# Two-layer model with routed experts: expert tiles of two sizes, one weight transfer a tile, other instruction orders

## The edit

Of a run's sorted rows, 12 tiles have 512 rows and 15 have 256 (`NFULL`, `NTILE`); the 12 whole tiles come first. The tables on VectorE give each tile its expert and its first row, whole tiles first. A half tile does each operation on 256 columns and scatters two pieces in place of four. All weights of an expert lie in one row of `wall`, and one transfer brings them into one of three buffers (`ew`), for each tile. The stage times of the scheduler are other numbers, half tiles have their own, `PULL` has a constant for each chain, and `links()` adds edges between successive tiles that count in a stage's rank. The part-filled blanks at the end of each expert's rows shrink from 512 to 256 rows.

```diff
+CH = C // 2
...
-SETS = [[0, 1, 2, 3], [4, 5, 6, 7]]
-NSETS = len(SETS)
-NQ = 2 * NSETS
-SET_OF = {b: h for h, bs in enumerate(SETS) for b in bs}
-REGION = [len(bs) * S + C for bs in SETS]
-ROWS_X = [E * r + (E - 1) * C for r in REGION]
-NTILE = [2 * len(bs) * S // C + E - 1 for bs in SETS]
+SETS = [[0, 1, 2, 3], [4, 5, 6, 7], [0, 1, 2, 3], [4, 5, 6, 7]]
+NSETS = 2
+NQ = len(SETS)
+SET_OF = [{b: q for q in qs for b in SETS[q]} for qs in (range(NSETS), range(NSETS, NQ))]
+REGION = [len(bs) * S + CH for bs in SETS]
+ROWS_X = [E * r + (E - 1) * CH for r in REGION]
+PAIRS = [2 * len(bs) * S for bs in SETS]
+NFULL = [(n // CH - E) // 2 for n in PAIRS]
+NTILE = [n // CH + E - 1 - f for n, f in zip(PAIRS, NFULL)]
 MAXT = max(NTILE)
-PAIRS = [2 * len(bs) * S for bs in SETS]
-ROWS_Y = [n + (2 * E - 1) * 2 * C for n in PAIRS]
-TILES = [(q, t) for q in range(NQ) for t in range(NTILE[q % NSETS])]
+ROWS_Y = [n + (2 * E - 1) * 2 * CH for n in PAIRS]
+TILES = [(q, t) for q in range(NQ) for t in range(NTILE[q])]
 BASE = [TILES.index((q, 0)) for q in range(NQ)]
...
+def rows_of(q, t):
+    return C if t < NFULL[q] else CH
+def sent_before(u, k):
+    return sum(16 * rows_of(*TILES[v]) // P for v in range(k, u, 2))
...
+PULL = {"start": -749.56, "rows": 2056.36, "late": -1348.42, "rest": 819.45, "norm": -1089.48, "route": 1225.9,
+        "prep": 3591.97, "split": -161.62, "att": -31.3, "mlp": 1080.69, "lambda": -1816.76, "gamma": -2307.38,
+        "again": -1297.06, "dot": -489.88, "spill": 508.53, "tails": 409.76, "tables": -528.3, "weights": -2673.67,
+        "lx": 662.41, "lw": -1984.32, "x": -222.06, "up": 2504.17, "down": 786.09, "load1": -4259.55, "yl": -2026.95,
+        "comb": -5529.25, "turn": -1670.8, "rank": -157, "lru": -184.43, "mlp1": -170.73, "shared": 670.27,
+        "yf": 4450.2, "fin": -449.02, "out": 2927.12}
+LINKS = []
...
+def links():
+    out = []
+    for u, i in enumerate(TILES):
+        x, up, dn = (tile_stage(k, u) for k in ("X", "Eu", "Ed"))
+        out += [("PE", x, up), ("PE", up, dn)]
+        if u + 1 < len(TILES):
+            out += [("PE", dn, tile_stage("X", u + 1)), ("POOL", dn, tile_stage("Ed", u + 1))]
+    for b in range(B - 1):
+        out += [("PE", ("D1", (b, 1)), ("T3", (b + 1, 0)))]
+    return out
...
+                tail[n] = steps[n][0] + 0.2 + max([tail[a] for a in after[n]], default=0.0)
...
+            free[e] = at + (1.0 if s in ("LX", "LW") else 0.1)
             dma = max(dma, at + 0.1) + us
...
-        eup = sb("eup", [P, ER, W1UP], F32R)
-        erest = sb("erest", [P, RR, WREST])
+        ew = sb("ew", [P, ER, W1UP + W1REST])
...
-                row = sp.value_load(tabi[0:1, q, 1, t:t + 1], min_val=0, max_val=ROWS_X[q % NSETS] - C)
-                sp.dma_start(xg[:, u % XR, :, :].rearrange("p j w -> p (j w)"),
-                             xs[q][bass.ds(row, C), :].rearrange("(p j) w -> p (j w)", j=4)).then_inc(xg_in[u % XR], 16)
-            def load_ups(q, t):
-                u = BASE[q] + t
+                n = rows_of(q, t)
+                row = sp.value_load(tabi[0:1, q, 1, t:t + 1], min_val=0, max_val=ROWS_X[q] - n)
+                sp.dma_start(xg[:, u % XR, 0:n // P, :].rearrange("p j w -> p (j w)"),
+                             xs[q][bass.ds(row, n), :].rearrange("(p j) w -> p (j w)", j=n // P)).then_inc(xg_in[u % XR], 16)
+            def load_weights(q, t):
+                u, layer = BASE[q] + t, q // NSETS
                 if u == 0:
                     sp.wait_ge(w2_out, 64)
-                    sp.wait_ge(w3_out, 64)
+                    sp.wait_ge(w3_out, 80)
                 if u == BASE[NSETS]:
                     sp.wait_ge(raw_out, 32 * (NW_CHUNKS - 1))
                 if u >= ER:
-                    done_on_pe(sp, *tile_stage("Eu", BASE[NSETS] - 1 if BASE[NSETS] <= u < BASE[NSETS] + ER else u - ER))
-                e = sp.value_load(tabi[0:1, q, 0, t:t + 1], min_val=0, max_val=E - 1)
-                if q < NSETS:
-                    src = wpack[:, PACK["e0"]:PACK["e0"] + HC * E, :].rearrange("p (e k) n -> p e (k n)", k=HC)[:, bass.ds(e, 1), :]
-                    sp.dma_start(eup0[:, u % ER, :], src.rearrange("p a w -> p (a w)")).then_inc(eup_in[u % ER], 16)
-                else:
-                    sp.dma_start(eup[:, u % ER, :].bitcast(F32), wup1[bass.ds(e, 1)].rearrange("a p w -> p (a w)"))\
-                        .then_inc(eup_in[u % ER], 16)
-            def load_downs(q, t):
-                u = BASE[q] + t
-                wrest, nr = ((wrest0, W0REST), (wrest1, W1REST))[q // NSETS]
-                if u >= RR:
-                    s, i = tile_stage("Ed", u - RR)
+                    s, i = tile_stage("Ed", u - ER)
                     read_out(sp, s, i, len(banks_of(s, i)) - 1)
                 e = sp.value_load(tabi[0:1, q, 0, t:t + 1], min_val=0, max_val=E - 1)
-                sp.dma_start(erest[:, u % RR, 0:nr],
-                             wrest[bass.ds(e, 1)].rearrange("a p w -> p (a w)")).then_inc(erest_in[u % RR], 16)
+                n = (W0UP + W0REST, W1UP + W1REST)[layer]
+                sp.dma_start(ew[:, u % ER, 0:n], wall[layer][bass.ds(e, 1)].rearrange("a p w -> p (a w)")).then_inc(ew_in[u % ER], 16)
...
-                    for j in range(4):
+                    for j in range(rows_of(q, t) // P):
...
+                    n = rows_of(*i)
+                    up, x0 = ew[:, u % ER, 0:W0UP], xt[:, u % 2, 0:n]
                     for k in range(2):
-                        fill(s, i, mm(take(s, i, k)[:], blk(up, k), x0, start=True, stop=True), k)
...
+                            fill(s, i, three(take(s, i, 2 * k + m)[:, 0:n], blk(up, q), blk(up, 4 + q), xhi[:, u % 2, 0:n],
+                                             xlo[:, u % 2, 0:n]), 2 * k + m)
...
+                    fill(s, i, down(take(s, i), slots, lambda k: blk(down_in, k), tiles=range(rows_of(*i) // P)))
...
+                do(v.tensor_tensor(nh[:], cbl, cst(f"eR{q}"), ALU.subtract))
+                do(v.tensor_scalar(nh[:], nh[:], 1.0 / CH, (CH - 1.0) / CH - 0.5 + 0.5 / CH, ALU.mult, ALU.add))
+                do(v.tensor_scalar(nh[:], nh[:], MAGIC, -MAGIC, ALU.add, ALU.add))
+                do(v.tensor_scalar(np_[:], nh[:], 0.5, -0.25, ALU.mult, ALU.add))
...
+                do(v.tensor_tensor(row, row, cst(f"units{q}")[:, 0:n], ALU.add))
+                v.tensor_scalar(used[:, 0:1], used[:, 0:1], -2.0 * CH, None, ALU.mult)
+                do(v.tensor_scalar(row, row, float(CH), None, ALU.mult))
+                do(v.tensor_scalar(tbr[:, halves], tbr[:, halves], used[:, 0:1], None, ALU.add))
+                do(v.scalar_tensor_tensor(out=row, in0=own, scalar=float(REGION[q]), in1=row, op0=ALU.mult, op1=ALU.add))
```

More of the change, by code:

```diff
@@ L52 @@
 ER = 3
-RR = 4
 HD, HE = 4, 4
@@ L82, in banks_of @@
         return (1,) if i[0] == 0 else ()
+    if s == "E0d" and rows_of(*i) == CH:
+        return (1,)
     return BANKS.get(s, ())
-WORK = {"FA": "PE .8 DVE .5", "FK": "PE 2.5 DVE 1", "FC": "PE .8 DVE .4", "FR": "PE 1.2 DVE 1.2", "EB": "PE .5 DVE .2",
+WORK = {"FA": "PE 1.2 DVE .4", "FK": "PE 2.7 DVE 1.1", "FC": "PE .8 DVE .6", "FR": "PE 1.9 DVE .9", "EB": "PE .5 DVE .2",
         "XF": "SP 10", "XI": "SP 2.8", "GE": "SP 3.5", "WR": "SP 8",
[14 rows of a table removed]
[14 rows of a table added]
+HALF = {"X0": "PE .31 ACT .45 DVE .25", "E0u": "PE 1 ACT .9", "E0d": "PE 1.05 DVE .45 POOL 2.4",
+        "X1": "PE .31 ACT .36 DVE .7", "E1u": "PE 1.6 ACT .9 DVE .9", "E1d": "PE 1.05 DVE .4 POOL 2.4"}
+HALF = {s: tuple(zip(w.split()[::2], map(float, w.split()[1::2]))) for s, w in HALF.items()}
 WORK = {s: tuple(zip(w.split()[::2], map(float, w.split()[1::2]))) for s, w in WORK.items()}
 def work(s, i):
-    return (("ACT", 0.6), ("PE", 0.4), ("DVE", 1.2)) if (s, i) == ("W", (0,)) else WORK[s]
+    if (s, i) == ("W", (0,)):
+        return ("ACT", 0.6), ("PE", 0.4), ("DVE", 1.2)
+    if s == "LW":
+        return WORK[f"LW{i[0] // NSETS}"]
+    if s in HALF and rows_of(*i) == CH:
+        return HALF[s]
+    return WORK[s]
 TABLE = {"AG": "gelu", "E0u": "gelu", "U0": "tanh", "U1": "tanh", "SU": "silu", "E1u": "silu", "CS": "silu", "FU": "silu",
@@ L361, in rings, with graph @@
     return held
-def schedule():
+def links():
[8 more added lines that the diff above has]
+    return out
+def graph():
     parts = chains()
-    steps, tail, where = {}, {}, {}
+    steps, tail = {}, {}
     for p, stages in parts.items():
         for s, i in stages:
-            where[s, i] = p
             for k, (e, us) in enumerate(work(s, i)):
-                if len(GROUPS[i[0]] if s in ("LN", "RP") else (0,)) > 1 and (s == "LN" or e == "POOL"):
-                    us *= 2
+                if s in ("LN", "RP") and len(GROUPS[i[0]]) > 1:
+                    us *= 2 if e in ("ACT", "POOL") else 1.3
                 before = needs(s, i, e) + ([((s, i), work(s, i)[k - 1][0])] if k else [])
[L376 to L382, removed]
```

(139 more changed lines are left out.)

165 lines of the change are left out of this document (76 added, 89 removed), and 28 rows, old and new, of the table WORK.

## The computation

```python
# layer 0: topw, topi = top_k(xn @ gate_w + gate_b, 2)
h  = gelu(einsum("bsd,edh->ebsh", xn, ew1) + eb1)      # 8 experts, 128 -> 256
eo = einsum("ebsh,ehd->ebsd", h, ew2) + eb2            # 256 -> 128
# layer 1: scores = softmax(x @ gate_w + gate_b), the two best of them
glu = silu(x @ w1 + b1) * (x @ w2 + b2)                # 8 experts, 128 -> 256, twice
out = glu @ w3 + b3                                    # 256 -> 128
```

## The kernel as it stood

| what | value |
|---|---|
| time, median of 3 | 1356.5 us (1352.46 to 1357.06) |
| profiled execution, its time and its span | 1355.43 us, 1353.4 us |
| TensorE matmul busy | 1087.5 us (80%) |
| VectorE, ScalarE, GpSimd busy | 823.4, 702.1, 685.7 us |
| TensorE busy, 400 to 500 us (first expert tiles) | 79.00 us |
| TensorE busy, 700 to 800 us | 99.77 us |
| TensorE busy, 800 to 900 us | 71.29 us |
| TensorE busy, 1100 to 1200 us | 92.41 us |
| moved by DMA | 196.05 MB, mean 145 GB/s |

### Profiler output for the unedited kernel

How to read it: one execution, slowest core, us unless ns; L and a number is a source line. 1 busy time by engine, 2 the same in 40 slices (tenths; PEclk the granted TensorE clock), 3 DMA queues, 4 the chain that set the end, 5 groups by cost and what they waited for, 6 DMA issues and landing times.

```text
span 1353.4 us, 22153 instructions
## 1 busy us (share of the span) xinstructions
PE 1087.5 (80%) x6609; PEld 917.4 (68%) x6609; DVE 823.4 (61%) x2523; ACT 702.1 (52%) x1257; POOL 685.7 (51%) x867
## 2 busy tenths in 40 slices
PE   6667789798837988578999993886999998999940
PEld 5567678687724666456877883765788787888830
DVE  7889988778631111377743475787455553555567
ACT  5446553755423444557876655466635452343534
POOL 0366517575544777630554575005554767744650
PEclk9878789799977999789999997999999998999975
DMA  9812143233526666542243237211465466754848
GB/s 321 220 48 76 48 149 114 76 104 100 159 74 208 178 170 163 181 144 88 72 109 101 65 106 227 86 66 46 140 193 152 143 196 207 239 165 145 291 164 258
DMA packets 123918, 196.05 MB, mean 145 GB/s; under 512 B 19848, under 2 KB 86168, under 8 KB 123032
## 3 DMA queue, kind: packets, MB, share of 16 engines
q1 hardware_dynamic: 103832, 153.35, 38.4%
q0 software_dynamic: 19968, 41.29, 8.8%
HBM read 133.09 MB, written 79.02 MB: 157 GB/s over the span
## 4 chain that ended last, share of the span: by engine, by line
PE 26%; POOL 10%; DVE 9%; issue 6%; DMA 4%; ACT 2%; SPq 0%; POOLq 0%; DVEq 0%; ACTq 0%
PE bank L1233 10%; POOL ys L1206 6%; PE bank L1223 4%; POOL xs L983 4%; PE bank L1224 4%; PE bank L1225 4%; DMA ys<-yo,yidx 2%; PE bank L1419 2%; DVE zr L2194 1%; DMA ain<-shd 1%; PE bank L1411 1%; DVE hid L2266 1%; PE bank L1471 1%; DMA xg<-xs 1%; ACT zr L1650 1%
## 5 line engine op out<-in xcount | busy, mean ns | idle before, releaser
L1206 POOL DMA_INDIRECT ys<-yo,yidx x368 | 358.6, 974 | 308.5 <-DVE yo L2157 124.7
L983 POOL DMA_INDIRECT xs<-zp,sli x256 | 255.2, 997 | 248.1 <-DVE sli L1790 172.8
L1233 PEld LDWEIGHTS bank<-erest,hid 128*128 128x128 f32 x1472 | 180.9, 197 | 34.2 <-issue 31.5
L1233 PE MATMUL bank<-erest,hid 128*128 128x129 f32 (+1 forms) x1472 | 186.0, 281 | 20.9 <-ACT hid L1629 12.0
L1233 PE MATMUL bank<-lf,hid 128*128 128x128 f32 x1024 | 129.5, 288 | 24.8 <-DVE hid L2266 21.5
L1233 PEld LDWEIGHTS bank<-lf,hid 128*128 128x128 f32 x1024 | 126.8, 204 | 31.6 <-issue 19.1
L1419 PE MATMUL bank<-xt,eup 128*128 128x512 f32 x184 | 94.7, 650 | 30.1 <-DMA eup<-wpack_in 15.4
L1637 ACT ACTIVATE hid<-bank,erest 128x512 f32<-128x512 f32 x92 | 61.9, 687 | 88.1 <-PE bank L1225 77.5
L2157 DVE TENSOR_TENSOR yo<-bank,erest 128x258 f32<-128x258 f32 x92 | 36.0, 422 | 107.8 <-PE bank L1233 45.9
L1629 ACT ACTIVATE hid<-bank,erest 128x512 f32<-128x512 f32 x92 | 61.3, 686 | 72.2 <-PE bank L1419 50.6
L1223 PE MATMUL bank<-thi,wr 128*128 128x512 f32 x160 | 78.8, 493 | 14.2 <-DVE hid L2266 7.6
(11 more groups left out here) (355 smaller groups left out, 2400.3 us busy)
## 6 DMA issues: line engine op xcount, KB each, us to landing
xg<-xs SPq DMA_DIRECT2D x92, 260.0 KB
eup<-wup SPq DMA_DIRECT2D x46, 512.0 KB, 4.7
erest<-wrest SPq DMA_DIRECT2D x46, 194.5 KB
erest<-wrest SPq DMA_DIRECT2D x46, 194.0 KB
xs<-sel_in SPq DMA_DIRECT2D x32, 260.0 KB, 4.0
yy<-ys SPq DMA_DIRECT2D x8, 1032.0 KB
yy<-ys SPq DMA_DIRECT2D x8, 1024.0 KB, 8.2
xs<-sel_in SPq DMA_DIRECT2D x4, 1820.0 KB, 19.4
```

The lines of the kernel that those rows point to most:

```text
L983: g.indirect_dma_start(xs[NSETS * layer + SET_OF[b]], bass.IndirectOffsetOnAxis(ap=sli[:, c, t:t + 1], axis=0), zp[:, n % ZR, k, :], None) ...
L1206: g.indirect_dma_start(ys[q], bass.IndirectOffsetOnAxis(ap=yidx[:, u % 4, j:j + 1], axis=0), yo[:, u % 2, j, 0:w], None).then_inc(ysd[u % ...
L1233: ins = mm(bank[:, o * n:(o + 1) * n], hid[:, h, j * P:(j + 1) * P], w(k), start=(k == 0), stop=(k == len(slots) - 1))
```

## On the chip

Run time went down by 7.8%.

The changed kernel takes 1249.35 us (median of 4, 1244.94 to 1252.15) against 1355.76 us for the kernel before (median of 4 there too); the ratio is 0.9216 with a 95% interval of 0.9183 to 0.9248, so 106 us or 7.8% less. The profiled execution has a span of 1243.1 us, the one before had 1353.4 us.

A forecast was written before the change was run, and what follows sets the result against it. In the four runs of expert tiles TensorE and GpSimd were taken to work at nearly the same pace, both on the path. 1356.5 - 85 + 10 - 10 = 1271.5, said as 1270 us, range 1215 to 1318 us.

The forecast's parts named there:

- The saving of TensorE work: In the four runs of expert tiles, 15.2% fewer rows cut TensorE's 559.8 us of matmul groups by 85 us.
- GpSimd's saving: Scatters of the expert tiles' results fall from 368 to 312, 55 us less, keeping GpSimd from becoming the new limit.
- The new orders: New instruction orders on all engines also touch work outside the tiles; 10 us of gain, from TensorE's 266 us without work.
- The cost of 16 more tiles: 108 expert tiles in place of 92, each with its own chain of hand-overs, add 10 us.
- The rival, half tiles at the pace of their weights: Layer-1 half tiles wait on 6.6 us weight loads, losing 88 us, ending near 1358 us; chance of slower 0.05.

## Afterwards

### Why the prediction was right in its total, and where its terms were off

The forecast was 1270 us (1215 to 1318), the measured time is 1249.35 us, 106 us below the kernel before. The main cause is the two parts of the change together: the tile split, which takes padding rows out of TensorE's work, and the new instruction orders, which take out idle time and let the split count. (The recipe for the orders is the scheduler's stage times, the links between successive tiles, a constant for each chain of stages, and some small constants.) With all tiles put back to 512 rows under the new recipe the kernel took 1315.8 us, so the new orders alone are worth 39 us, and the split 67 us on top of them. With the split kept and the recipe of before it took 1332.1 us, so the split alone is worth 22 us, and the new orders 83 us on top of it. All these runs but the kernel before have the one weight transfer and its three buffers; the transfer was tested and brings nothing, the buffers were not tested.

That the total came within 21 us is partly luck: a term forecast too large and a term forecast too small offset each other.

*The saving of TensorE work: right in kind, too large.* The forecast added six groups of matmuls to 559.8 us and took 15.2% of that, the share of rows saved, for 85 us. Three of those groups take turns on TensorE, and their records overlap: a 512-column matmul started every 0.23 us and was recorded for 0.39. Counted once, the tiles' work was 477.4 us, and it fell to 412.0 us, by 65.4 us or 13.7%. Of these the split alone makes 54 us (477.4 to 423.1 us with the recipe of before, 465.8 to 412.0 us with the new one), and the rest comes with the orders. So the base was 82 us too large, and the share somewhat: 11.5% of the tiles' work with the recipe held. Why it is less than the 15.2% of the rows is not shown; half matmuls started every 0.12 us, which is about half of 0.23. The page "Perfetto Trace Analysis" of the Trainium skill says in its section "Identifying the Most-Contended Engine" that matmul busy share is not a good measure of how close a kernel is to the engine's limit, because pipelined instructions look smaller in the trace. The reason can't be checked here, as the ends of matmuls are modelled in these profiles; in them the records are longer than the distance of starts, and the sum of the six groups came out too large.

The forecast also took it that this saving goes into the time in full, whatever the orders. With the recipe of before it did not: TensorE was busy for 43 us less (1087.5 to 1044.5 us) and idle for 15 us more, so the span fell by 28 us and the median time by 22.

*GpSimd's saving:* 55 us were forecast, and its scatters of the results fell by 50.1 us (368 to 312 pieces). It was not the limit afterwards: 278 us of its idle time before these scatters (185.8 and 92.3) ended with the tiles' results from VectorE. The chain of work that ended last still spends 10% of the span on GpSimd, as it did before.

*The new orders: the term that failed.* The forecast gave them 10 us, since it had no row for them. They are worth 39 us with the old tiles and 83 us with the split. Over the whole change TensorE's idle time fell by 45 us (265.9 to 221.2 us). One cause stood in the trace before: rows for the first tile were gathered at 184 us, and the first up product started at 408 us, as its weights were prepared late. Ranking that one chain first in the kernel before, with no other change, took it from 1354.6 to 1318.1 us.

How much the orders would matter to the split could not be read from it: the same single step with split tiles gave 1313.8 us, so with that order the split gained 4 us, within the spread of the runs. There TensorE's saving of 41 us came back as idle time. Its waits for weights were 33.8 us in place of 0.9, and the time from the last routing to the end was 276 us in place of 235, with 39 of the 54 layer-1 tiles still to do. With the new orders 27 were left, and it took 219 us. Which of the two takes back the saving, and whether the new weight buffers are part of it, no run isolates.

The new stage times with the small constants (40 us by themselves), the links between tiles (20 us) and the constants of the chains (20 us more, on top of both) each contribute; the first two gave 63 us together. Which stage times matter was not tried.

*The cost of 16 more tiles:* 10 us were taken for hand-overs. No row shows it by itself and no run isolates it, so its size stays open.

*The rival, half tiles at the pace of their weights:* it came about only in small part. (Its price mixed two units: 723 KB was set against 512.0 KB, where the page counts 706.0 KB, so 4.7 us in proportion makes 6.5 us and not 6.6, and the price 83 us in place of 88.) TensorE's waits for the layer-1 weights were 14.5 us in all, 13.8 us of them after the last routing. There the chain that ended last runs through three weight loads (start us, duration us):

```profile
1168.57 5.00 DMA ew<-wall
...
1177.51 4.67 DMA ew<-wall
...
1187.57 4.42 DMA ew<-wall
```

With tiles of 512 rows under the new recipe these waits were 8.7 us. With the weights in two transfers in place of one, the kernel took 1247.4 us, the same; the one transfer was not part of the gain.

The 21 us by which the forecast was too high add up so. Idle time, for which orders and hand-overs together had been forecast at zero, fell by 45 us. TensorE's work fell by 20 us less than forecast. The spans differ by 4 us more than the medians (110 and 106 us). That is 45 - 20 - 4 = 21 us.

### What to carry to other kernels

Before a share is taken of an engine's groups, take the busy time of all their instructions together, or the distance of starts in the timeline: the sum of TensorE groups that take turns counts part of the time twice (559.8 us against 477.4 us here). Compare the work under one recipe, since the same 6,457 matmuls were busy for 1044.5 or 1021.9 us by the order alone. When a change cuts work that is one chain of many, and the orders are fixed ahead, look at whether the saving comes back as idle time, and where: count the units still to do when their last input arrives, and the waits for weights. Tile size and order should be tried together, two by two, since here 22 us and 39 us apart made 106 us together.

### What the runs showed of the hardware

Matmuls of 256 and 512 columns, each with its weight load, started 0.12 and 0.23 us apart at a granted clock of 1.00 (the 2.4 GHz level), a ratio of 0.52. So two halves cost about what one whole matmul costs, where the next one is ready. Their recorded lengths, 0.28 and 0.39 us, have a ratio of 0.72; as the ends are modelled, that says nothing of the cost.

The same 6,457 matmuls were busy for 1044.5 us at a mean granted clock of 0.908 and for 1021.9 us at 0.926. The two kernels differ only in the orders of the instructions.
